# Second cross attention: TensorE's order inside a stretch regrouped, weighing one stretch later

**Trace summary.** One profiled execution on the slowest core, in us unless ns is written; L12 is line 12 of the kernel. 1 busy time (PEld: TensorE's weight loads), 2 busy tenths in 40 slices (PEclk: granted clock), 3 DMA queues, 4 the chain that ended last, 5 costly groups with the idle time before them and its releaser, 6 DMA issues. The chain is left out here.

```text
span 2348.7 us, 63530 instructions
## 1 busy us (share of the span) xinstructions
PE 2138.4 (91%) x19301; PEld 1741.3 (74%) x19301; DVE 1749.0 (74%) x4453; ACT 1539.4 (66%) x4556; POOL 790.4 (34%) x877
## 2 busy tenths in 40 slices
PE   4999997999979999999999999999999999697707
PEld 2666666888857888888888888888888888575407
DVE  7888887688857777777777777777777776487896
ACT  3777775333327777777777777777777777447955
POOL 4989991000003333333333333333333333330000
PEclk9999996899989999999999999999999999899958
DMA  4321110000000000000000000000000000000005
GB/s 124 88 61 47 45 39 1 1 1 0 0 4 5 7 6 4 5 5 5 5 5 5 4 5 5 5 5 5 5 4 5 5 6 5 3 0 1 0 0 143
DMA packets 83863, 39.54 MB, mean 17 GB/s; under 512 B 16035, under 2 KB 83494, under 8 KB 83798
## 3 DMA queue, kind: packets, MB, share of 16 engines
q1 hardware_dynamic: 83504, 38.66, 6.0%
q10 hardware_dynamic: 294, 0.07, 0.0%
HBM read 30.31 MB, written 8.39 MB: 16 GB/s over the span
## 5 line engine op out<-in xcount | busy, mean ns | idle before, releaser
L1378 POOL TENSOR_TENSOR a_probs<-a_probs,a_rden 128x410 f32<-128x410 f32 x512 | 446.3, 872 | 878.6 <-DVE a_rden L1402 878.5
L1507 ACT ACTIVATE a_probs<-bank,a_negmax 128x205 f32<-128x205 f32 x1024 | 440.7, 444 | 27.3 <-DVE a_negmax L1396 24.4
L1396 DVE TENSOR_REDUCE a_negmax<-bank 128x2 f32<-128x410 f32 x512 | 274.7, 577 | 172.4 <-PE bank L1590 172.4
L1515 ACT COPY a_turned_probs<-bank 128x512 f32<-128x512 f32 x256 | 150.3, 587 | 260.3 <-PE bank L1599 260.3
L1615 PEld LDWEIGHTS bank<-a_turned_probs,a_v 128*64 128x64 f32 (+1 forms) x4096 | 219.8, 136 | 99.2 <-issue 99.2
L1615 PE MATMUL bank<-a_turned_probs,a_v 128*64 128x128 f32 (+1 forms) x4096 | 281.5, 278 | 1.1 <-ACT a_turned_probs L1515 0.8
L1599 PE MATMUL bank<-ident,a_probs 128*128 128x128 f32 (+1 forms) x2048 | 280.1, 280 | 2.1 <-ACT a_v L1529 1.5
L1599 PEld LDWEIGHTS bank<-ident,a_probs 128*128 128x128 f32 (+1 forms) x2048 | 221.1, 144 | 29.4 <-DVE a_q_lo L1436 2.4
L1507 ACT ACTIVATION_READ_ACCUMULATOR a_probs<-bank,a_negmax 128x1 f32 x1024 | 217.8, 213 | 0.0
L1443 DVE TENSOR_TENSOR a_k_lo<-bank,a_k_hi 128x412 fp32r<-128x412 f32 (+1 forms) x256 | 150.3, 587 | 69.3 <-ACT a_k_hi L1540 69.3
L1529 ACT COPY a_v<-bank 128x512 f32<-128x512 f32 (+1 forms) x256 | 153.0, 597 | 49.9 <-PE bank L51 49.9
(11 more groups left out here) (316 smaller groups left out, 5563.7 us busy)
## 6 DMA issues: line engine op xcount, KB each, us to landing
a_ctx<-in_ctx SPq DMA_DIRECT2D x128, 38.5 KB
a_ctx_by_row<-in_ctx SPq DMA_DIRECT2D x128, 38.5 KB
x<-in_x SPq DMA_DIRECT2D x8, 512.0 KB, 7.4
x_parked<-x SPq DMA_DIRECT2D x64, 64.0 KB, 1.6
x<-x_parked SPq DMA_DIRECT2D x16, 256.0 KB, 2.9
out_x<-x SPq DMA_DIRECT2D x16, 256.0 KB, 2.4
a_mask<-in_mask SPq DMA_DIRECT2D x16, 154.0 KB, 2.5
a_ctx_by_row<-in_ctx SPq DMA_DIRECT2D x64, 26.0 KB
```

Of the source, the lines that this page charges most:

```text
L1378: nc.gpsimd.tensor_tensor(probs[:, s % 4, :, :], probs[:, s % 4, :, :], rden[:, 2 * s:2 * s + 2].unsqueeze(2).to_broadcast([P, 2, J]), ALU ...
L1396: nc.vector.tensor_reduce(negmax[:, 2 * d:2 * d + 2, e], two(SCORES[d % 2][e])[:, :, 0:J], AX.X, ALU.max, negate=True).then_inc(max_done, 1)
L1507: x = nc.scalar.activation(probs[:, s % 4, e, :], two(SCORES[s // 2 % 2][e])[:, s % 2, 0:J], ACT.Exp, bias=negmax[:, s, e:e + 1], accum_ou ...
L1515: nc.scalar.copy(turnedP[:, s % 4, :, :, :], TURNED[s % 2][:, :].rearrange("p (k h t) -> p k h t", k=2, h=2)).then_inc(kept_by_act, 1)
```

**Old kernel.**

| what | value |
|---|---|
| median of 3 runs | 2349.99 us |
| the profiled execution's own time | 2350.64 us |
| its span | 2348.7 us |
| TensorE (PE) busy | 2138.4 us, 91% |
| TensorE weight loads (PEld) | 1741.3 us, 74% |
| VectorE (DVE) busy | 1749.0 us, 74% |
| ScalarE (ACT) busy | 1539.4 us, 66% |
| GpSimd (POOL) busy | 790.4 us, 34% |

**Task.**

```python
x = x + xattn0(ctx, layernorm(x), mask)      # 64 batches of 128 rows, 16 heads of 8
x = x + ffn0(layernorm(x))                   # shared and routed experts
# the part that is changed: x (64,128,128) gives the queries, [ctx (77 rows), latents] keys and values
lat = layer_norm(layernorm(x), ln_l_g, ln_l_b); c = layer_norm(ctx, ln_m_g, ln_m_b)
q = lat @ Wq                                 # 16 heads of 64
k, v = split(concat([c, lat], axis=1) @ Wkv) # 205 rows
attn = softmax(q k^T / 8)                    # (64, 16, 128, 205)
x = x + (attn v) @ Wout
x = x + ffn1(x)                              # quantised, all of float32
```

**Modification.** In each stretch TensorE's order was scores, turns, keys, queries, (rows or projection), values, weighing. It becomes scores, turns, weighing, (rows), keys, queries, values, (projection). Each pair of units is weighed one stretch later, so the kept copies of turned probabilities grow from four units to eight. The turned rows move from the end of bank 0 to bank 1. VectorE and ScalarE get their operations in a matching order.

```diff
@@ -1274,7 +1274,7 @@
         den = core.sb("a1_den", [P, 16], F32)
         rden = core.sb("a1_rden", [P, 16], F32)
         probs = core.sb("a1_probs", [P, 4, 2, J], F32)
-        turnedP = core.sb("a1_turned_probs", [P, 4, 2, 2, P], F32)
+        turnedP = core.sb("a1_turned_probs", [P, 8, 2, 2, P], F32)
         oT = core.sb("a1_oT", [P, 8, P], F32)
 
         ctx_in = [core.sem(f"a1_ctx_in{k}") for k in range(2)]
@@ -1308,7 +1308,7 @@
         parked = core.sem("a1_parked")
 
         NUM, SCORES = bank[3], (bank[4:6], bank[6:8])
-        QUERIES, ROWS = bank[0][:, 0:256], bank[0][:, 256:256 + J]
+        QUERIES, ROWS = bank[0][:, 0:256], bank[1][:, 0:J]
         KEYS, VALUES = bank[2][:, 0:2 * W], bank[1]
         TURNED = (bank[1], bank[0])
         FIRST = 5
@@ -1404,8 +1404,8 @@
             def keep_probs(m, s):
 
                 dve.wait_ge(probs_turned, 8 * m + s + 1)
-                wait(dve, av_done, 8 * m + s - 3)
-                nc.vector.tensor_copy(turnedP[:, s % 4, :, :, :], TURNED[s % 2][:, :].rearrange("p (k h t) -> p k h t", k=2, h=2)).then_inc(kept_by_dve, 1)
+                wait(dve, av_done, 8 * m + s - 7)
+                nc.vector.tensor_copy(turnedP[:, s, :, :, :], TURNED[s % 2][:, :].rearrange("p (k h t) -> p k h t", k=2, h=2)).then_inc(kept_by_dve, 1)
 
             def normal_rows(t, p):
 
@@ -1463,23 +1463,23 @@
                         keep_probs(late, 6)
                     if d and n is not None:
                         keep_probs(n, 2 * d - 2)
+                    if d == 1 and t is not None:
+                        scale_rows(t, q, ROWS)
                     if d == 2 and t is not None:
                         low_rows(t, batch.slot(3), q)
                     if n is not None:
                         invert(n, 2 * d)
-                        if unit(batch, d):
-                            low_keys(*unit(batch, d), KEYS)
-                            low_queries(*unit(batch, d), QUERIES)
-                    if d == 1 and t is not None:
-                        scale_rows(t, q, ROWS)
+                    if d == 0 and t is not None:
+                        normal_rows(t, q)
+                    if d == 3 and late is not None:
+                        statistics(late)
+                    if unit(batch, d):
+                        low_keys(*unit(batch, d), KEYS)
+                        low_queries(*unit(batch, d), QUERIES)
+                    if n is not None:
+                        invert(n, 2 * d + 1)
                     if d == 2 and late is not None:
                         add(late)
-                    if n is not None:
-                        invert(n, 2 * d + 1)
-                    if d == 0 and t is not None:
-                        normal_rows(t, q)
-                    if d == 2 and late is not None:
-                        statistics(late)
             normal_rows(0, 0)
             scale_rows(0, 0, FIRST_ROWS[0])
             normal_rows(1, 1)
@@ -1511,8 +1511,8 @@
             def keep_probs(m, s):
 
                 act.wait_ge(probs_turned, 8 * m + s + 1)
-                wait(act, av_done, 8 * m + s - 3)
-                nc.scalar.copy(turnedP[:, s % 4, :, :, :], TURNED[s % 2][:, :].rearrange("p (k h t) -> p k h t", k=2, h=2)).then_inc(kept_by_act, 1)
+                wait(act, av_done, 8 * m + s - 7)
+                nc.scalar.copy(turnedP[:, s, :, :, :], TURNED[s % 2][:, :].rearrange("p (k h t) -> p k h t", k=2, h=2)).then_inc(kept_by_act, 1)
 
             def keep_outputs(m, half):
                 act.wait_ge(av_done, 8 * m + 4 * half + 4)
@@ -1547,8 +1547,6 @@
             def step(batch):
                 late, n, t = batch(-1), batch(0), batch(3)
                 for d in range(4):
-                    if d in (0, 2) and late is not None:
-                        keep_outputs(late, d // 2)
                     if d == 2 and t is not None:
                         high_rows(t, batch.slot(3), (batch.k + 3) % 2)
                     if d < 2 and late is not None:
@@ -1557,11 +1555,11 @@
                         keep_probs(n, 2 * d - 3)
                     if n is not None:
                         exponential(n, 2 * d)
-                        if unit(batch, d):
-                            high_keys(*unit(batch, d), KEYS)
-                            if d == 1 and t is not None:
-                                act.wait_ge(turned, t + 1)
-                            high_queries(*unit(batch, d), QUERIES)
+                    if d in (0, 2) and late is not None:
+                        keep_outputs(late, d // 2)
+                    if unit(batch, d):
+                        high_keys(*unit(batch, d), KEYS)
+                        high_queries(*unit(batch, d), QUERIES)
                     if n is not None:
                         exponential(n, 2 * d + 1)
                         keep_values(n, d)
@@ -1613,7 +1611,7 @@
                     for k, (_, rows) in enumerate(BLOCKS):
                         for e in range(2):
                             mm = pe.matmul(NUM[64 * e:64 * e + 64, (u % 4) * P:(u % 4 + 1) * P], v[0:rows, k, 2 * u + e, :],
-                                           turnedP[0:rows, u % 4, k, e, :], start=(k == 0), stop=(k == 1))
+                                           turnedP[0:rows, u, k, e, :], start=(k == 0), stop=(k == 1))
                 mm.then_inc(av_done, 2)
 
             def values(n, batch, j):
@@ -1652,17 +1650,18 @@
             def step(batch):
                 late, n, t = batch(-1), batch(0), batch(3)
                 for d in range(4):
-                    following = None
+                    following = unit(batch, d)
                     if n is not None:
-                        following = unit(batch, d)
                         scores(n, batch, d)
                         before = 4 * n + FIRST + d
                         pe.wait_ge(q_lo_ready, min(before, 4 * NB) if isinstance(n, int) else before)
-                    if d == 2 and t is not None:
-                        pe.wait_ge(kv_ready, 2 * t + 2)
                     if d < 2 and late is not None:
+                        if batch.n is not None:
+                            kept(pe, late, 3 + 2 * d)
                         turn_probs(late, 5 + 2 * d)
                     if d >= 2 and n is not None:
+                        if batch.n is not None:
+                            kept(pe, n - (d == 2), 7 if d == 2 else 1)
                         turn_probs(n, 2 * d - 3)
                     if n is not None:
                         wait(pe, v_kept, 4 * n + d)
@@ -1672,6 +1671,13 @@
                         turn_probs(late, 6)
                     if d and n is not None:
                         turn_probs(n, 2 * d - 2)
+                    if d < 3 and late is not None:
+                        weigh(late, 2 + 2 * d)
+                    if d == 3 and n is not None:
+                        weigh(n, 0)
+                    if d == 1 and t is not None:
+                        kept(pe, n, 0)
+                        turn_rows(t, ROWS)
                     if following:
                         u, c, odd = following
                         pe.wait_ge(k_lo_ready, u)
@@ -1684,15 +1690,11 @@
                             kept(pe, n, 2 * d - 3)
                         queries(c, odd, QUERIES)
                     if d == 1 and t is not None:
-                        turn_rows(t, ROWS)
+                        pe.wait_ge(kv_ready, 2 * t + 2)
+                    if n is not None:
+                        values(n, batch, d)
                     if d == 2 and late is not None:
                         project(late)
-                    if n is not None:
-                        values(n, batch, d)
-                    if d < 2 and late is not None:
-                        weigh(late, 4 + 2 * d)
-                    if d >= 2 and n is not None:
-                        weigh(n, 2 * d - 4)
             for k in range(2):
                 pe.matmul(SCORES[1][k][:, :], kv[:, 0, 0:P], kv[:, :, :], start=True, stop=True)
             for t in range(3):
```

**Forecast.** TensorE, busy 899.50 of 900 us, was taken to bound the second attention. Of 0.37 us lost a stretch (95 us), about 0.3 (75 us) would be gained, giving 2275 us, 8 times in 10 between 2235 and 2320.

**Effect.** Change in run time: +2.2%.

The changed kernel takes 2403.42 us (median of 4 runs, 2401.9 to 2403.45) against 2350.83 us for the kernel before: a ratio of 1.0221, 95% interval [1.0209, 1.0234], 52.6 us slower. The profiled execution has a span of 2399.9 us. The forecast was 2275 us.

What follows compares the result with a forecast made beforehand.

Steps and rivals of the forecast that it cites:

- TensorE bounds the stage: Second attention: TensorE is busy for 899.50 of 900 us, ScalarE and VectorE for 671 and 643; a batch takes 20.5 us.
- The loss at each change of group: TensorE, values and weighing: time lost where one kind of work follows another, within 0.37 us a stretch, 95 us in all.
- The drain behind the weighing partly stays: Behind weighing, 0.17 us over its loads before; some of this drain should stay, now ahead of the keys.
- The values no longer wait for the even copy, and rows no longer split queries from values: Ahead of the values: weighing, keys and queries cover VectorE's even copy, whose wait put the first product 0.10 us over.
- 0.3 us a stretch, 75 us, are kept as gain: TensorE, each stretch: of 0.37 us lost, about 0.3 us is gained by the new order, 75 us in all.
- Slack: ScalarE needs 15.2 us a batch, so it fits: ScalarE must copy the values out before the next even turn; its 15.2 us a batch should fit into about 19.3.
- counter-case: Keys and queries through high/low parts and values' copy end after TensorE's next turn: 0.4 us against 0.3, 2375 us; slower 0.06.
- Range and chances: Whole kernel: 8 times in 10 between 2235 and 2320 us; faster by over 0.2% 0.90, within 0.04, slower 0.06.
- three gaps in one stretch: Time over at the values' first product (0.10 us), their third (0.10) and the weighing (0.17); together 0.37 us a stretch.

**Why the prediction was wrong.**

The forecast was 2275 us, faster; the kernel takes 2403.4 us, 52.6 us more than before.

**The main cause.** TensorE loses time wherever the part of the array in use changes, and the new order has 16 such changes a batch where the old one had 12. Scores take the array in row halves, weighing in column halves, all other groups whole. Of the four stretches of a batch, each had three changes before: scores to turns, values to weighing, weighing to scores. After, each has four: scores to turns, turns to weighing, weighing to keys or rows, and values or projection to scores. So the two groups in halves, which were neighbours, were parted.

What a change costs shows when the weighing is rewritten in whole products (one head's probabilities used for two, so the results are wrong, the stream as long). In the new order turns to weighing then falls from 1.02 to 0.93 us, weighing to keys from 1.03 to 0.81, and the first product of the keys from 0.29 to 0.27: 0.33 us for two changes. In the old order one change goes, and values to weighing falls from 0.85 to 0.76, weighing to scores from 1.03 to 0.98: 0.14 us. The difference, 0.19 us a stretch, is an estimate, from the traces' means, of what the added change costs. It stands bare in three stretches, 0.57 of the 0.91 us by which a batch became longer. In d = 1 it is nearly covered: turns to rows takes 2.18 us with the weighing in halves and 2.14 with whole products. The rows seem to wait there for VectorE's copy of the even turned unit; they start 0.24 us after its end in both kernels, as they do in the two orders below, where the trace names this wait. The other 0.34 us are new waits, in d = 0 and d = 1, less the old ones that went.

The times of the rewritten kernels bear it out: the old order takes 2332.7 us and the new one 2352.2, so that the change then costs 19.5 us, not 52.6. So 33 us, about three fifths, hang on the weighing's form. The rest, with both kernels rewritten, is mostly the new order's waits: from scores to turns it takes 0.58 us a batch more than the old one. The rewriting also halves the number of the weighing's products and loads; but inside the group a pair in column halves and one whole product both take 0.11 us, and the time is saved at the group's two ends.

Two orders with fewer changes and right results were measured too. With the weighing put ahead of the turns, 12 changes again, turns to keys went back to 0.85 us, but the kernel took 2522.3 us; with the weighing behind the values again in three stretches it took 2446.1 us. In both the rows of d = 1, now in bank 1, wait for VectorE's copy out of that bank with no weighing to cover it (turns to rows 2.15 us). So they bear out the gap and say nothing on the total; that the new order would win with its changes taken away isn't shown.

The Trainium skill, "TensorEngine Tiling (Array Packing)", section Key Properties, says that changing the tiling mode, not just the tile, drains TensorE. The trace agrees, also from one kind of halves to the other: the last pair of the weighing takes 0.20 us to the first scores, as it does to the keys, where the pairs ahead of it take 0.11.

**Step by step.**

- *TensorE bounds the stage.* Right in the main: the engines beside it were less busy after, and most of what a batch lost is in its own order. But part of it is waits for VectorE, 0.32 us ahead of the turns alone.
- *The loss at each change of group (0.10 behind the values, 0.17 behind the weighing) comes from float32 next to fp32r.* This step failed. Values to a float32 projection takes 0.695 us, three products at 0.23, nothing over; values to fp32r scores takes 0.79 to 0.84. Turns and weighing are both float32, and yet turns to weighing takes 1.02 us, 0.93 with the weighing in whole products of the same type. What costs is the change of shape: the same rows of the trace before had 128*64 and 64*128 against 128*128 beside their types.
- *The drain behind the weighing partly stays.* It stays whole: 1.03 us to keys as to scores, and the first product of the keys takes 0.29 us for 0.27 besides.
- *The values no longer wait for the even copy, and rows no longer split queries from values.* Right for the even copy, with 0.25 us a batch in d = 0 and 3. The rows' own line fell by 0.16 us, but 0.13 of it is lost again: the rows now lie in bank 1, and the values of d = 1, which go into that bank, wait for VectorE to empty it (queries to values 0.49 us, for 0.36 in the other stretches). The gain was more than spent on the turns alone, +0.72 us a batch.
- *0.3 us a stretch, 75 us, are kept as gain.* The stretch lost 0.23 us on average (21.42 - 20.51 = 0.91 a batch).
- *Slack: ScalarE needs 15.2 us a batch, so it fits.* A share of busy time was taken for a chain. Queries leave their bank through ScalarE's high part and VectorE's low part, and the turns of the next stretch go into that bank; with the weighing no longer between, they wait 0.32 us a batch. The forecast's own counter-case named this kind of chain, in every stretch and at 0.4 us, with a chance of 0.06 for anything slower; it shows in two stretches of four, and is the smaller part. Its figure of 2375 us comes nearer to the 2403.4 than the forecast does, but by a cause that made less than half of the loss.
- *Range and chances.* 0.90 for faster rested on one reading of three gaps in one stretch, without asking which other property changes at the same places.

With the semaphore waits of the weighing taken away from between turns and weighing, the gap stayed 1.02 us and the time 2405.6 us: waits ahead of a load aren't the price. What the share of each wait is in the remaining 20 us isn't settled: with VectorE's low parts moved ahead of its other work the kernel took 2468.1 us, since another wait, for the turned rows' bank, grew by 1.0 us a batch and hid the answer.

**What to carry to other kernels.**

When TensorE's order is regrouped, list for each neighbouring pair which part of the array both use, and count the changes. Between groups that use it whole, two groups in different halves make three changes side by side and four apart. Price each gap from start to start in the old trace by the pair it stands between, not by the group it follows, and together with the first product behind it, since time can move from the one to the other. Before a group is moved, ask what it covers: a filler of 1.03 us between a write into a bank and the next use of that bank may be worth more than the gaps around it.

**What was not expected of the hardware.**

- Changing the part of the array in use costs about 0.15 to 0.2 us, part of it ahead of the change and part behind. The last product ahead of it takes 0.09 to 0.10 us more to the next start (values 0.32 for 0.23, projection 0.20 for 0.11, turns 0.20 for 0.11, weighing and scores 0.20 for 0.11). The first product of the weighing takes 0.16 us behind a change, and 0.11 in the whole form behind none. What the last product loses is the same from whole to halves, from halves to whole, and from one kind of halves to the other.
- A change between fp32r and float32 with whole products on both sides costs nothing in sum. Fp32r to float32 shows nothing at all (0.23 us for the last product of the values ahead of the projection). From float32 to fp32r the first product takes about 0.08 us more (keys behind turns 0.27 us for 0.19; values behind the projection 0.31 for 0.23), but the last one ahead takes 0.08 less (0.03 for 0.11 in both). So 0.85 us for turns to keys, compared with turns to weighing, looks 0.08 us better than it is.
- TensorE's busy figure was 899.5 of 900 us in the faster kernel, 886 in the one 52.6 us slower, and 870.52 in the one that took 2352.2 us: it doesn't order them.
